# The router of a mixture-of-experts kernel reads x1 itself, with its layernorm folded into the logits

**Profiler page.** How to read it: one execution, slowest core, us unless ns; L and a number is a source line. 1 busy time by engine, 2 the same in 40 slices (tenths; PEclk the granted TensorE clock), 3 DMA queues, 4 the chain that set the end, 5 groups by cost and what they waited for, 6 DMA issues and landing times.

```text
span 935.7 us, 16679 instructions
## 1 busy us (share of the span) xinstructions
PE 779.1 (83%) x3558; PEld 629.9 (67%) x3559; DVE 609.7 (65%) x1068; ACT 398.9 (43%) x659; POOL 339.4 (36%) x383
## 2 busy tenths in 40 slices
PE   5345472536999999999999999999999999999980
PEld 2124252525778888878888887887788878888870
DVE  3786788793766754876767767666766577684540
ACT  3957958513242423343343524543552254342220
POOL 1533475764642423332332424232333232323220
PEclk9756575555999999999999999999999999999985
DMA  8501050715155453565728466567657365633236
GB/s 284 188 0 46 1 80 12 181 43 158 48 141 131 121 151 68 171 167 139 220 54 223 112 163 192 122 174 214 172 114 194 67 188 123 175 60 58 54 57 191
DMA packets 70850, 118.34 MB, mean 126 GB/s; under 512 B 28886, under 2 KB 31190, under 8 KB 70678
## 3 DMA queue, kind: packets, MB, share of 16 engines
q1 hardware_dynamic: 32678, 78.68, 25.9%
q0 software_dynamic: 18336, 38.35, 21.4%
q10 hardware_dynamic: 19728, 0.15, 1.2%
HBM read 87.98 MB, written 33.36 MB: 130 GB/s over the span
## 4 chain that ended last, share of the span: by engine, by line
PE 62%; DMA 4%; POOL 4%; issue 4%; DVE 4%; ACT 2%; ACTq 1%; DVEq 1%; SPq 0%; POOLq 0%
PE gate_up_ps L841 35%; PE bank L841 20%; POOL slot_rows L395 3%; PE bank L823 3%; PE bank L831 3%; DMA xg<-xn_rows,gslot 3%; DMA slot_rows<-payload,slot_i 1%; ACT w L654 1%; PE gate_up_ps L738 1%; POOL acc_rows L444 1%; DVE hl L1024 1%; DMA gslot<-slot_rows 0%; DVE hot L1151 0%; DVE w L1061 0%; DVE st L1119 0%
## 5 line engine op out<-in xcount | busy, mean ns | idle before, releaser
L841 PE MATMUL gate_up_ps<-w,xh 128*128 (+1 forms) x1152 | 364.9, 398 | 0.3 <-DVE xl L1019 0.3
L444 POOL DMA_INDIRECT acc_rows<-yb,aslot x72 | 125.6, 1745 | 424.9 <-ACT yb L636 417.0
L841 PEld LDWEIGHTS gate_up_ps<-w,xh 128*128 128x128 f32 x1152 | 212.8, 190 | 41.5 <-issue 0.5
L841 PE MATMUL gate_up_ps<-w,xl 128*128 (+1 forms) x576 | 226.8, 394 | 0.0
L841 PE MATMUL bank<-w,hh 128*128 (+1 forms) x576 | 181.2, 396 | 7.1 <-DVE hl L1024 6.4
L629 ACT ACTIVATE sg<-gc 128x512 f32<-128x512 f32 x72 | 45.7, 634 | 221.9 <-DVE gc L1034 221.9
L1030 DVE TENSOR_TENSOR gu<-gate_up_ps,bgu 128x1024 f32<-128x1024 f32 x72 | 88.1, 1224 | 70.6 <-PE gate_up_ps L841 70.1
L841 PEld LDWEIGHTS bank<-w,hh 128*128 128x128 f32 x576 | 108.1, 190 | 35.6 <-issue 13.9
L1024 DVE TENSOR_TENSOR hl<-bank,hh 128x512 fp32r<-128x512 f32 x72 | 49.5, 688 | 117.5 <-ACT hh L623 117.5
L841 PEld LDWEIGHTS gate_up_ps<-w,xl 128*128 128x128 f32 x576 | 109.1, 189 | 23.6
L1061 DVE TENSOR_TENSOR w<-raw_w,w 128x1536 f32 x56 | 96.2, 1758 | 26.7 <-issue 18.0
(11 more groups left out here) (201 smaller groups left out, 814.1 us busy)
## 6 DMA issues: line engine op xcount, KB each, us to landing
raw_w<-_L_ffn_gate_up_proj_dram SPq DMA_DIRECT2D x64, 512.0 KB
raw_w<-in_L_ffn_down_proj_dram SPq DMA_DIRECT2D x64, 256.0 KB
bgu<-n_gate_up_proj_bias_dram SPq DMA_DIRECT2D x16, 512.0 KB
x_sb<-in_x_dram SPq DMA_DIRECT2D x4, 1024.0 KB, 11.2
xn_rows<-xn SPq DMA_DIRECT2D x4, 1024.0 KB, 8.7
acc_rows<-xn SPq DMA_DIRECT2D x4, 1024.0 KB, 4.8
xg<-xn_rows,gslot POOLq DMA_INDIRECT x74, 5.3
acc_rows<-yb,aslot POOLq DMA_INDIRECT x72, 4.9
```

Of the source, the lines that this page charges most:

```text
L444: pool.indirect_dma_start(acc_d, bass.IndirectOffsetOnAxis(aslot[:, k, 0:1], 0), yb[:, k % 2, :], None, compute_op=ALU.add).then_inc(S["ad ...
L841: last = nc.tensor.matmul(out_ps, lhs[:, rows], w[:, bass.ds(buf, 1), part, c, cols].rearrange("p a d -> p (a d)"), start=(m == 0), stop=( ...
```

**Old kernel.**

- time before, median of 3 (lowest to highest): 937.96 us (934.18 to 938.0)
- time of the profiled execution: 937.57 us
- its span: 935.7 us
- TensorE (PE) busy: 779.1 us, 83%
- VectorE (DVE) busy: 609.7 us, 65%
- ScalarE (ACT) busy: 398.9 us, 43%
- GpSimd (POOL) busy: 339.4 us, 36%
- granted TensorE clock, mean: 0.886 of full speed

**Task.**

```
h = layernorm(x1)                        # no scale, no shift
logits = h @ router_weight.T + router_bias
top_val, top_idx = top_k(logits, 4);  score = softmax(top_val)
gate_up = h @ gate_up_proj[e] + gate_up_bias[e]
gate, up = min(gate_up[..., ::2], 7), clip(gate_up[..., 1::2], -7, 7)
y_e = ((up + 1) * gate * sigmoid(1.702 * gate)) @ down_proj[e] + down_bias[e]
out = x1 + sum over the chosen e of score_e * y_e
```

**Modification.** TensorE transposes x1 in place of xn2, so the router's products are those of the raw rows. With r2 = 1/sqrt(var + eps) and b2 = -mean * r2 for each row, the logits are r2 * (x1 @ W.T) + (b2 * rsum + router_bias), where rsum holds the sum of each expert's router weights, made once at the start by four products with a matrix of ones. VectorE makes the bracket (`shift`) behind the statistics and then four fused operations on the logits instead of one addition. On ScalarE the copies of the transposed rows come first, with the square root between the second and the third of them, and the normalised rows are written last, for the experts and the store only.

```diff
--- before.py
+++ after.py
@@ -157,6 +157,8 @@
 
         rwT = sb("rwT", [P, HC * E])
         rb_sb = sb("rb_sb", [P, E])
+        rsum = sb("rsum", [P, E])
+        shift = sb("shift", [P, RT, E])
         bd_sb = sb("bd_sb", [BD_ROWS, H], f32r)
         lower = sb("lower", [P, P])
         ones = sb("ones", [P, P])
@@ -229,7 +231,7 @@
         total_i = sb("total_i", [P, 1], i32)
         words = sb("words", [P, 2], i32)
         S = {}
-        for name in ("const_in", "ctx_in_s", "ctx_rest_in", "pad_out", "pool_c", "dve_c", "zeroed", "bd_in", "bd_high", "bd_split", "dense_high", "dense_split", "wT_ps", "wT_done", "gam_done",
+        for name in ("const_in", "ctx_in_s", "ctx_rest_in", "pad_out", "pool_c", "dve_c", "rsum_ps", "zeroed", "bd_in", "bd_high", "bd_split", "dense_high", "dense_split", "wT_ps", "wT_done", "gam_done",
                      "ctxT_ps", "ctxT_done", "q_ps", "k_ps", "qk_done", "s_ps", "s_done", "sig_done",
                      "a_done", "at_ps", "x1_done", "var1", "sd1", "aff1", "base_done", "var2", "sd2", "aff2",
                      "xn2_done", "xn2_out", "xt_ps", "xt_done", "logit_ps", "dl_done", "ex_done", "hot_done",
@@ -540,20 +542,20 @@
                                          bias=b1[:, b % 2, r:r + 1], scale=s1[:, b % 2, r:r + 1]).then_inc(S["base_done"], 1)
 
             def norm(b):
-                act.wait_ge(S["var2"], b + 1)
-                nc.scalar.activation(sd[:], mv[:, :, 1], ACT.Sqrt, bias=eps_c[:]).then_inc(S["sd2"], 1)
+                if b:
+                    act.wait_ge(S["logit_ps"], b)
+                for r in range(RT):
+                    act.wait_ge(S["xt_ps"], RT * b + r + 1)
+                    nc.scalar.copy(xn2T[:, r, :], ps_t[r % 2]).then_inc(S["xt_done"], 1)
+                    if r == 1:
+                        act.wait_ge(S["var2"], b + 1)
+                        nc.scalar.activation(sd[:], mv[:, :, 1], ACT.Sqrt, bias=eps_c[:]).then_inc(S["sd2"], 1)
                 act.wait_ge(S["aff2"], b + 1)
                 if b:
                     act.wait_ge(S["acc_out"], 16 * b)
-                    act.wait_ge(S["xt_ps"], RT * b)
                 for r in range(RT):
                     nc.scalar.activation(xn2[:, r, :], x1[:, r, :], ACT.Identity,
                                          bias=b2[:, r:r + 1], scale=r2[:, r:r + 1]).then_inc(S["xn2_done"], 1)
-                if b:
-                    act.wait_ge(S["logit_ps"], b)
-                for r in range(RT):
-                    act.wait_ge(S["xt_ps"], RT * b + r + 1)
-                    nc.scalar.copy(xn2T[:, r, :], ps_t[r % 2]).then_inc(S["xt_done"], 1)
 
             def exponentials(b):
                 act.wait_ge(S["dl_done"], b + 1)
@@ -707,6 +709,10 @@
                 last = T_(ps_rw[:, c * E:(c + 1) * E], rw_sb[:, c * P:(c + 1) * P], ident[0:E, 0:E])
             last.then_inc(S["wT_ps"], 1)
             pe.wait_ge(S["ctx_in_s"], 16)
+            pe.wait_ge(S["wT_done"], 3)
+            for c in range(HC):
+                last = nc.tensor.matmul(ps_rw[:, 0:E], ones[:], rwT[:, c * E:(c + 1) * E], start=(c == 0), stop=(c == HC - 1))
+            last.then_inc(S["rsum_ps"], 1)
 
             def project(b):
                 if b:
@@ -797,11 +803,10 @@
                     pe.wait_ge(S["bo_done"], RT * b)
                 for r in range(RT):
                     i = RT * b + r
-                    pe.wait_ge(S["xn2_done"], i + 1)
                     if i >= 2:
                         pe.wait_ge(S["xt_done"], i - 1)
                     for c in range(HC):
-                        last = T_(ps_t[r % 2][:, c * P:(c + 1) * P], xn2[:, r, c * P:(c + 1) * P], ident[:])
+                        last = T_(ps_t[r % 2][:, c * P:(c + 1) * P], x1[:, r, c * P:(c + 1) * P], ident[:])
                     last.then_inc(S["xt_ps"], 1)
                     if r:
                         router_products(b, r - 1)
@@ -930,6 +935,8 @@
             V.tensor_copy(wqT[:], ps_k[:, 0:P]).then_inc(S["wT_done"], 1)
             V.tensor_copy(wkT[:], ps_k[:, P:2 * P]).then_inc(S["wT_done"], 1)
             V.tensor_copy(rwT[:], ps_rw).then_inc(S["wT_done"], 1)
+            dve.wait_ge(S["rsum_ps"], 1)
+            link(V.tensor_copy(rsum[:], ps_rw[:, 0:E]))
             dve.wait_ge(S["gam_done"], 1)
             link(V.tensor_scalar(gam[:, 2:3], gam[:, 1:2], 0.5, None, ALU.mult))
             link(V.tensor_scalar(gam[:, 3:4], gam[:, 1:2], -1.0, 1.0, ALU.mult, ALU.add))
@@ -1110,6 +1117,7 @@
 
                     dve.wait_ge(S["xn2_done"], RT * b)
                     dve.wait_ge(S["bo_done"], RT * b)
+                    dve.wait_ge(S["xt_ps"], RT * b)
                 for r in range(RT):
                     dve.wait_ge(S["at_ps"], RT * b + r + 1)
                     V.scalar_tensor_tensor(out=x1[:, r, :], in0=ps_t[r % 2], scalar=gam[:, 2:3],
@@ -1128,6 +1136,10 @@
                 link(V.reciprocal(r2[:], sd[:]))
                 link(V.tensor_tensor(b2[:], mv[:, :, 0], r2[:], ALU.mult))
                 V.tensor_scalar(b2[:], b2[:], -1.0, None, ALU.mult).then_inc(S["aff2"], 1)
+                dve.wait_ge(S["aff2"], b + 1)
+                for r in range(RT):
+                    send(V.scalar_tensor_tensor(out=shift[:, r, :], in0=rsum[:], scalar=b2[:, r:r + 1], in1=rb_sb[:],
+                                                op0=ALU.mult, op1=ALU.add))
                 if b + 2 < NB:
                     sim_statistics(b + 2)
 
@@ -1137,8 +1149,11 @@
                     first_guess(b + 2)
 
                 dve.wait_ge(S["logit_ps"], b + 1)
-                link(V.tensor_tensor(logit[:], ps_logit.rearrange("p (r e) -> p r e", e=E),
-                                     rb_sb[:].unsqueeze(1).broadcast_to([P, RT, E]), ALU.add))
+                join()
+                for r in range(RT):
+                    send(V.scalar_tensor_tensor(out=logit[:, r, :], in0=ps_logit[:, r * E:(r + 1) * E], scalar=r2[:, r:r + 1],
+                                                in1=shift[:, r, :], op0=ALU.mult, op1=ALU.add))
+                join()
                 for r in range(RT):
                     send(V.max(best[:, r, :], logit[:, r, :]))
                 join()
```

More of the change, by code:

```diff
@@ L542, in norm @@
             def norm(b):
-                act.wait_ge(S["var2"], b + 1)
-                nc.scalar.activation(sd[:], mv[:, :, 1], ACT.Sqrt, bias=eps_c[:]).then_inc(S["sd2"], 1)
-                act.wait_ge(S["aff2"], b + 1)
-                if b:
-                    act.wait_ge(S["acc_out"], 16 * b)
-                    act.wait_ge(S["xt_ps"], RT * b)
-                for r in range(RT):
-                    nc.scalar.activation(xn2[:, r, :], x1[:, r, :], ACT.Identity,
-                                         bias=b2[:, r:r + 1], scale=r2[:, r:r + 1]).then_inc(S["xn2_done"], 1)
                 if b:
@@ L556, in norm @@
                     nc.scalar.copy(xn2T[:, r, :], ps_t[r % 2]).then_inc(S["xt_done"], 1)
+                    if r == 1:
+                        act.wait_ge(S["var2"], b + 1)
+                        nc.scalar.activation(sd[:], mv[:, :, 1], ACT.Sqrt, bias=eps_c[:]).then_inc(S["sd2"], 1)
+                act.wait_ge(S["aff2"], b + 1)
+                if b:
+                    act.wait_ge(S["acc_out"], 16 * b)
+                for r in range(RT):
+                    nc.scalar.activation(xn2[:, r, :], x1[:, r, :], ACT.Identity,
+                                         bias=b2[:, r:r + 1], scale=r2[:, r:r + 1]).then_inc(S["xn2_done"], 1)
             def exponentials(b):
```

**Outcome.** The kernel now needs 0.57% more time.

| | before | after |
|---|---|---|
| median of 17 runs each (lowest to highest) | 934.32 us (930.45 to 938.0) | 939.99 us (935.59 to 942.45) |
| ratio, 95% interval | | 1.0057 (1.004 to 1.0075) |
| the profiled execution, its span | 937.57, 935.7 us | 940.08, 938.2 us |

The change makes the kernel slower by 5.3 us (0.0057 x 934.32). With more runs the kernel before is at 934.32 us and not at 937.96, so the forecast time of 940 us was met from a lower start: the forecast rise of 2.3 us was less than half of the measured one. Most of the weight, 0.70, lay on a change within 0.5%; the measured 0.57% (0.40 to 0.75) lies just beyond it, where the forecast had put 0.22.

The account below looks back on a forecast made before the run. The end was taken to hang on the routing stage's third batch, whose payload releases the scatters the first gathered tile needs. Terms +2.0 +1.6 +0.5 -1.8 = +2.3 us on 938.0 gave a forecast of 940 us, range 935.5 to 944.

Parts of the forecast that it names:

- The wait in the third batch: Routing stage, third batch: VectorE's 3.10 us wait for a TensorE product queued behind the router's products goes.
- The third batch: Routing stage: 3.1 us of wait removed, less about 1.0 us of later VectorE and 0.3 us of logits; net 1.8 us gained.
- The second batch: Routing stage: root about 1.6 us later, four shift operations about 0.45 us, faster logits give nothing; 2.0 us lost.
- The first batch: Routing stage: should lose about 1.6 us by the same order as the second batch.
- The row sums: Row-sum products at the start of the kernel: 0.5 us lost.
- The expert stage: Expert tiles after the routing stage: untouched by the change.
- The other way: First two batches: later root hidden behind other waits, only the third batch's 3.1 us count; time 935.5 us.
- The time, 940 us: Whole kernel: forecast 940 us, from a sum of +2.3 us on 938.0, range 935.5 to 944.

**Why the prediction was right in time and wrong in size.**

The main cause of the 5.3 us is that the change delayed two points early in the routing stage, while the wait that it removed in the third batch did not set the pace. The four row-sum products at the head of TensorE's queue delayed the start by 2.5 us; in the kernel as changed, moving them alone took the third batch's payload back by 2.1 us (the payload is VectorE's last copy of a batch's rows and scores; GpSimd scatters it, and the expert stage's first gathers hang on the third one). And the first batch became 3.2 us longer: the square root, put behind two copies on ScalarE, came 1.1 us later and pushed a tiny VectorE product (0.32 us there before) into GpSimd's subtraction of the weight halves, where it took 2.89 us. With the root alone put back, the four new shift operations met the same subtraction instead and took 3.73 us in place of 0.67. With the sums moved to an idle stretch, the root back ahead of the copies and the shift operations out of the subtraction's way, and the router still on x1, the kernel measured 0.9989 of the kernel before (0.9966 to 1.0012), where the change as made measured 1.0057 (1.004 to 1.0075).

Behind the first batch's payload GpSimd sets the pace. In the traces of all eight kernels that were run, with the root early or late and with the removed wait or without it, the second payload comes 11.96 to 11.98 us behind the end of GpSimd's subtraction in that batch and the third 5.80 or 5.81 us, as VectorE is held there until the subtraction is over. That the pace is GpSimd's is read from these traces; no run moved GpSimd's work.

Point by point:

- The wait in the third batch was to go. It did: VectorE waited 3.10 us there for TensorE before, and 0.31 us after, 2.8 us less. TensorE's router products ended at 186.21 us in after, and VectorE's flags came at 190.63.
- The third batch was to gain 1.8 us net, from 3.1 us of wait less 1.0 of later VectorE and 0.3 of logits. This step failed: from the second payload to the third, after needed 41.71 us and before 41.72. On VectorE the root came 1.0 us later (a wait of 1.44 us in place of 0.43) and not 0.5, as the table load, which was over long before the root in the kernel before, now starts only behind the second copy. The shift operations took 0.67 us, and the logits 0.66 in place of 0.23. VectorE was still 0.75 us early behind the logits, and lost that to GpSimd's cast, which held one operation 1.66 us in place of 0.91; the next one was held by GpSimd's subtraction for 3.62 us in both kernels.
- The second batch was to lose 2.0 us, 1.6 by the root and 0.45 by the shift. It lost 0.5 (payload to payload, 48.08 us before and 48.60 after). The root was 1.1 us later, as only the two copies are new there: the table load stood behind other copies before as well. The shift took 0.67. But at the end of the thresholds VectorE had met GpSimd's cast and subtraction in before too, 1.65 and 3.10 us for operations of 0.17 and 0.19, so coming later it was only held for less time (0.38 and 3.07). The 0.5 us left stands in GpSimd's sixteen scatters before its cast, 21.09 us in place of 20.55. In the kernel before, with nothing added but the unused row sums at the start, they took 21.12 and the second batch 48.60 us as well, so neither the late root nor the shift is needed for it; its cause stays open.
- The first batch was to lose about 1.6 us by the same order as the second. This step failed too. Counted from the first guess for the second batch to the first payload, it lost 3.2 us (66.03 us before, 69.19 after). It was argued by likeness to the second batch, and its own rows were not read. They show the product at 81.65 us and GpSimd's subtraction from 82.04 us, a margin of 0.07 us behind the product's end, which a root later by 1.1 us was bound to lose. The change also gained something there that the forecast did not have: from the third batch's first guess to the first payload it is 9.97 us in place of 11.26, in every kernel that has the change, as VectorE's wait for ScalarE's exponentials fell from 3.17 to 1.42 us.
- The row sums were to cost 0.5 us at the start, for which no row was given. This term was mis-sized. They cost 2.55 us to ScalarE's first copy: 0.80 us of waiting for VectorE's copy of the transposed router weights, which the context's transposes had not needed, and then 1.86 us of products. Moving them alone to an idle stretch of TensorE's queue took the payload back by 2.06 us and the kernel to 1.0035 (1.0013 to 1.0058). Put into the kernel before, unused, the same products at the same place cost 5.8 us by the timing (3.5 to 8.0), more than the 2.5 us that its trace shows; that rest stays open.
- The expert stage was to be untouched. From the fourth tile on that holds: from its bias addition to the one of the last tile, 68 tiles on, it is 629.4 us before and 628.2 after. Its entry is not steady, though. Between the third and the fourth tile stand the fourth batch's scatters and gathers, and that stretch took 13.15 us in the trace of before and 11.17 in after. It would be easy to call the 2 us something the change gave back. A second trace of nearly the kernel before (with unused row sums late) had 11.31 us, so the 2 us are no mark of the change. They are part of why the two spans differ by only 2.5 us where the medians differ by 5.7.
- The other way, that the later root is hidden in the first two batches and the time is 935.5 us, came true in the second batch only: there the pace is GpSimd's. In the first the root was not hidden, and in the third the 3.1 us did not count.
- The time, 940 us, was forecast from a kernel before at 938.0 us; over more runs that is 934.3. The rise was 5.3 us and not 2.3. The start was 3.7 us too high and the rise 3.0 too low, so the time fits by luck to within a microsecond. The terms of the rise missed in both directions too: 0.5 for 2.5 at the start, 1.6 for 3.2, 2.0 for 0.5 and a gain of 1.8 for none in the three batches.

The page "SBUF — State Buffer" of the Trainium skill, in its section "Who interferes with whom", says that a VectorE operation with two inputs in SBUF contends with a GpSimd operation that reads SBUF, and that the one that comes second waits until the first is through, while one with a single SBUF input outside the two-port modes does not contend. By that rule the trace agrees: the product of 128x4 with two inputs took 2.89 us and ended with GpSimd's subtraction, and the statistics with one input kept their 2.46 us beside it.

**What to carry to other kernels.**

Before an operation is made later, look in the trace at what the other engines start within a microsecond or two behind it. Here a root late by 1.1 us cost 2.6 us more, because a VectorE operation of two inputs lost its place ahead of a GpSimd operation of 3.4 us. Work that is done once and needed late goes to a stretch where its engine is idle, and not to the head of its queue, however small it is. And each turn of an unrolled loop has neighbours of its own: with the same edit the three batches became 3.2, 0.5 and 0.0 us longer. A wait is worth its length only if nothing further on holds the same engine: 2.8 us of waiting went in the third batch, and the engine was held by GpSimd until the same point all the same.

**What was not expected of the hardware.**

The windows view gives busy time of TensorE, its granted clock (1.00 is the level of 2.4 GHz), the share of the DMA engines and GB/s. At the entry into the expert stage, in the kernel before, and then in the changed kernel with the square root back ahead of the copies and the shift operations later:

```profile
265.00:270.00 5.00, 2.73 (x14) 0.90 0.55 94
```

```profile
265.00:270.00 5.00, 1.91 (x7) 0.65 0.58 161
```

TensorE waits there for one gather, and the same gather began a fall of the clock in some runs and not in others: in after the wait was 1.87 us and the clock stayed at 1.00; in before it was 2.27 us and the clock from 270 to 275 us was 0.76. GpSimd needed 1.01 us for that gather in before, and 2.38 in the other of these two kernels, with no change in what it does:

```profile
264.39 1.01 POOL L435 DMA_INDIRECT xg<-xn_rows,gslot  x1 [4.12 <-DMA gslot<-slot_rows]
```

```profile
263.38 2.38 POOL L437 DMA_INDIRECT xg<-xn_rows,gslot  x1 [4.12 <-DMA gslot<-slot_rows]
```

In six of the eight traces the gather took 1.01 us; in the other two it took 2.19 and 2.38 us, TensorE waited 4.11 and 4.00 us, and the third to the fourth tile took 15.02 and 15.71 us, the two longest. Why it is now the one and now the other was not settled. The start varies too. The same eight products of the first scores took 6.26 us in the changed kernel with its row sums moved, and 3.79 us in the one that also had the root and the shift moved, two kernels that are equal up to that point:

```profile
15.30 6.26 PE L735 MATMUL bank<-kT,qT 128*128 128x512 f32 x8 [0.68 <-ACT kT L504]
```

```profile
15.30 3.79 PE L734 MATMUL bank<-kT,qT 128*128 128x512 f32 x8 [0.68 <-ACT kT L504]
```

The granted clock reads 1.00 from 10 to 20 us in both. Steps of 2 us in a single trace of this kernel are therefore no evidence by themselves. The loop between two fixed points and the waits inside it are steadier: in the kernel before and in the same kernel with unused row sums late it is 155.83 and 155.88 us, and with the same sums early 156.44.
